# A two-layer gated cross-attention kernel: 64-row tiles for the short half of a contraction, row maxima head by head in four steps, and a re-ordered start

## The chip, the core and the metric

The kernel runs on one NeuronCore of a Trainium2 chip, in one launch. The metric is device time in microseconds, the median of three runs. One more execution was taken with the hardware profiler; every time of an instruction below is from that one. The engines are named as the profile names them: PE is the matrix engine (PEld its weight loads), DVE the vector engine, ACT the scalar engine, POOL GpSimd, SP the engine that issues most of the DMAs (SPq is its queue, ACTq the DMA issues of ACT).

## What is computed

```
x = x + tanh(g_xattn[0]) * cross_attention_0(layernorm(x), ctx, mask)   # Wq, Wkv, no biases
x = x + tanh(g_ffn[0])   * mixture_of_experts(layernorm(x))             # 8 experts, 2 per batch
x = x + tanh(g_xattn[1]) * cross_attention_1(layernorm(x), ctx)         # w_q, w_k, w_v, w_o with biases b_q, b_k, b_v, b_o
x = x + tanh(g_ffn[1])   * fixed_point_ffn(layernorm(x))
```

with x of 16 batches x 100 rows x 256, ctx of 16 x 361 x 192, and 16 heads of 16. In both attentions k and v are `ctx @ w`, a contraction over 192. The softmax subtracts each row's maximum over the 361 keys. All is f32; the products of q and k are made from bf16 pieces that are stacked along the contraction (96 rows for the maxima, 99 with the maxima themselves).

## The kernel before, in words

Everything stays in SBUF; each engine's program is written out by hand, with semaphores between engines. A layer of attention is a pipeline over batches. `step(layer, b)` on each engine holds the work of four batches at different stages: for batch b+2 the context is transposed (L783 the last 64 of the 192 columns, L789 the first 128), q and k are projected (L799, L805, L807) and cut into bf16 pieces (DVE L1204 to L1244, ACT L527 and L531, POOL L483), which SP spreads into `stack` by eight DMAs (L364); for batch b v is projected (L744, L745) and each pair of heads gets its score rows (`row_scores`, L851) and its row maxima (`row_max`, L1290); for batch b-1 the maxima are turned (L753, called `turn_max` below) and sent into `stack` by a DMA of ACT (L549), and then scores (L868), exponentials (L558) and weighted sums (L885) run in four chunks; for batch b-2 the sums are divided and, in layer 1, projected (L825, ACT L563, L834) and added to x (`add_to_x`).

A step in the middle of a layer has, in PE's order: v of key tiles 0 and 1, pair 0 of the rows, `turn_max`, the turn of xn, v of key tile 2, pair 1, context and q, pair 2, k for half 0 of the output columns, pair 3, scores of chunk 0, k for half 1, pair 4, scores 1, sums 0, pair 5, scores 2, sums 1, pair 6, scores 3, the turn of the sums, pair 7, sums 2 and 3. `rows_ps` has two banks, one for each head of a pair. PE may write pair i+1 only when DVE has reduced both heads of pair i. Steps 14 and 15 of a layer (the last two with rows) have nothing to project, so there pairs 1, 2 and 3 follow one another with nothing between.

The contraction over 192 is done as 128 rows (L744, L805) and then 65 rows (L745, L807): 64 columns of the context and one row of ones against a bias row, which is zero in layer 0. Each f32 matmul of the program is two instructions in the trace.

At the start ACT reads the first two batches of x, then the other fourteen; the statistics of those fourteen stand on DVE between step(0,-2) and step(0,-1), and so do a square root and a tanh on ACT.

## Time and profile before

| | |
|---|---|
| median of 3 runs | 947.88 us (947.73 to 948.45) |
| the profiled execution, its own time | 950.09 us |
| its span | 948.0 us, 21978 instructions |
| PE busy | 886.4 us (94%) |
| DVE busy | 630.2 us (66%) |
| ACT busy | 462.2 us (49%) |
| chain that ended last | PE 81%, DVE 12%, issue 3%, DMA 2% |
| chain by line | L851 10%, L885 9%, L868 8%, L744 5%, L745 4%, L805 4%, L807 4% |

Layer 0's attention takes the span up to about 300 us, the experts up to about 545 us, layer 1's attention up to about 830 us and the last feed-forward the rest. A busy engine isn't the bound by itself: what matters in each stretch is which engine the others wait for, and that is read from the chain of waits and the timeline.

### The profile page before, as it was taken

To read this page: it belongs to the slowest core of one execution; us is meant where nothing else is said; L and a number is where in the kernel's file an instruction comes from. 1 tells how busy PE (TensorE), PEld (TensorE's weight loads), DVE (VectorE), ACT (ScalarE), POOL (GpSimd) and SP (SyncE) were. 2 spreads that over 40 slices of the span, in tenths; PEclk is the share of its full clock that TensorE was granted. 3 is DMA by queue.
4 is the path that set the end of the run, shared out by engine and by line. 5 is a ranking of instruction groups with operands and counts; after the bars stand their busy time and mean duration, and the time that the engine had idled before them with its cause. 6 is when DMAs were issued, how large, how long until landed. Compare 5 with 4: busy or idle time off the path is not lost.

```text
span 948.0 us, 21978 instructions
## 1 busy us (share of the span) xinstructions
PE 886.4 (94%) x8507; PEld 666.4 (70%) x8507; DVE 630.2 (66%) x1359; ACT 462.2 (49%) x941; POOL 91.0 (10%) x73
## 2 busy tenths in 40 slices
PE   4689999999978999999999979999999998879996
PEld 3467777777756988889888857777777775546553
DVE  3668888788852533333333567888888886377997
ACT  2345767676634421111121326657566563467884
POOL 0101101010100000000000100100001000014442
PEclk9779999999988999999999979999999998889999
DMA  5576766666662734444453364466653643000001
GB/s 134 98 167 131 155 141 146 140 145 140 147 150 75 232 116 167 143 146 166 134 163 116 73 129 89 94 119 143 146 116 77 114 80 61 2 1 1 18 18 35
DMA packets 92937, 105.96 MB, mean 112 GB/s; under 512 B 9089, under 2 KB 84287, under 8 KB 92735
## 3 DMA queue, kind: packets, MB, share of 16 engines
q1 hardware_dynamic: 89519, 102.61, 45.3%
q10 hardware_dynamic: 3316, 1.95, 0.9%
q8 instruction: 69, 1.13, 0.5%
q14 instruction: 33, 0.27, 0.1%
HBM read 57.10 MB, written 1.64 MB: 62 GB/s over the span
## 4 chain that ended last, share of the span: by engine, by line
PE 81%; DVE 12%; issue 3%; DMA 2%; ACT 1%; DVEq 0%; POOL 0%; SPq 0%
PE st_ps L946 11%; PE rows_ps L851 10%; PE o_ps L885 9%; PE st_ps L868 8%; PE st_ps L931 6%; PE rows_ps L931 6%; PE st_ps L744 5%; PE st_ps L745 4%; PE a_ps L805 4%; PE a_ps L807 4%; PE o_ps L799 3%; DVE rowmax L1290 2%; PE a_ps L834 2%; DVE expert_w L1559 2%; DVE expert_w L1580 2%
## 5 line engine op out<-in xcount | busy, mean ns | idle before, releaser
L1290 DVE TENSOR_REDUCE rowmax<-rows_ps 100x2 f32<-100x722 f32 x256 | 232.4, 908 | 79.6 <-PE rows_ps L851 75.4
L558 ACT ACTIVATE probs<-st_ps 128x400 f32<-128x400 f32 (+1 forms) x384 | 164.8, 505 | 107.2 <-PE st_ps L868 106.7
L851 PE MATMUL rows_ps<-stack 96*128 96x361 bf16 x512 | 127.9, 333 | 19.5 <-DVE rowmax L1290 18.4
L483 POOL TENSOR_TENSOR parts<-krest,parts 128x722 bf16<-128x722 f32 x32 | 47.5, 1483 | 733.8 <-ACT parts L531 733.8
L946 PE MATMUL st_ps<-expert_w,stack 128*100 x512 | 115.9, 379 | 0.0
L868 PEld LDWEIGHTS st_ps<-stack 99*128 99x128 bf16 x1536 | 87.6, 102 | 24.3 <-DMA stack<-mT 4.8
L868 PE MATMUL st_ps<-stack 99*128 99x100 bf16 x1536 | 97.6, 214 | 4.4 <-DMA stack<-mT 4.0
L946 PEld LDWEIGHTS st_ps<-expert_w,stack 128*100 128x100 f32 x512 | 83.1, 167 | 22.2
L626 ACT ACTIVATE stack<-stack 128x800 f32<-128x800 f32 x32 | 27.8, 870 | 144.2 <-DVE stack L1351 144.2
L851 PEld LDWEIGHTS rows_ps<-stack 96*128 96x128 bf16 x512 | 40.7, 101 | 74.0 <-DVE rowmax L1290 49.9
L885 PE MATMUL o_ps<-probs,v 128*32 128x100 f32 (+1 forms) x3072 | 92.0, 258 | 0.0
L885 PEld LDWEIGHTS o_ps<-probs,v 128*32 128x32 f32 (+1 forms) x3072 | 66.7, 112 | 16.8 <-ACT probs L558 9.3
L502 ACT ACTIVATE v<-st_ps 128x256 f32<-128x256 f32 (+1 forms) x96 | 36.5, 383 | 55.1 <-PE st_ps L745 51.7
L744 PE MATMUL st_ps<-wv,ctxT 128*128 128x256 f32 (+1 forms) x192 | 62.1, 406 | 0.3 <-DVE x L1375 0.3
L745 PE MATMUL st_ps<-wv,ctxT 65*128 65x256 f32 (+1 forms) x192 | 60.0, 395 | 0.0
L1375 DVE SCALAR_TENSOR_TENSOR x<-st_ps,weight_all,x 100x256 f32<-100x256 f32 x32 | 15.5, 484 | 57.4 <-PE st_ps L946 57.1
L488 POOL TENSOR_TENSOR expert_w<-expert_w 128x400 f32<-128x400 f32 x32 | 42.1, 1317 | 112.7 <-ACT expert_w L695 112.7
L805 PE MATMUL a_ps<-ctxT,wk 128*128 128x361 f32 x128 | 52.9, 495 | 0.0
L976 PE MATMUL rows_ps<-xnT_all,expert_w 128*128 128x400 f32 x128 | 50.2, 517 | 2.0 <-ACT expert_w L679 2.0
L807 PE MATMUL a_ps<-ctxT,wk 65*128 65x361 f32 x128 | 50.1, 472 | 0.0
L531 ACT ACTIVATE parts<-krest 128x1444 bf16<-128x1444 f32 x32 | 45.5, 1422 | 7.2 <-DVE krest L1244 7.2
L695 ACT ACTIVATE expert_w<-expert_w,gelu_bias 128x400 f32<-128x400 f32 x64 | 36.6, 619 | 16.9 <-DVE expert_w L1559 16.9
(166 smaller groups left out, 1347.9 us busy)
## 6 DMA issues: line engine op xcount, KB each, us to landing
stack<-parts SPq DMA_DIRECT2D x256, 172.9 KB, 4.4
stack<-in_e_w SPq DMA_DIRECT2D x21, 1024.0 KB, 5.1
parts<-in_e_w SPq DMA_DIRECT2D x11, 1024.0 KB, 5.2
expert_w<-in_e_w SPq DMA_DIRECT2D x16, 512.0 KB, 5.0
context<-in_ctx SPq DMA_DIRECT2D x32, 192.0 KB, 3.7
context<-in_ctx SPq DMA_DIRECT2D x32, 78.8 KB, 3.7
expert_w<-in_f_w SPq DMA_DIRECT2D x2, 1024.0 KB, 6.8
out_x<-x SPq DMA_DIRECT2D x16, 100.0 KB
```

The costliest lines, as they stand in the source:

```text
L558: act.activation(probs[c % P_BUFS][0:rows, kt, :], st_ps[0:rows, kt, 0:CHUNK * S], ACT.Exp, scale=SCALE).then_inc(exp_done, 1)
L744: pe.matmul(st_ps[0:rows, kt, 0:C], ctxT[n % 2][:, 0, keys], wv[:, 0, :], start=True, stop=False)
L745: pe.matmul(st_ps[0:rows, kt, 0:C], ctxT[n % 2][0:LO + 1, 1, keys], wv[0:LO + 1, 1, :], start=False, stop=True).then_inc(v_ps, 1)
L805: pe.matmul(a_ps[:, g, 0:SC], wk[:, 0, g * 128:(g + 1) * 128], ctxT[n % 2][:, 0, :], start=True, stop=False)
L807: pe.matmul(a_ps[:, g, 0:SC], wk[0:LO + 1, 1, g * 128:(g + 1) * 128], ctxT[n % 2][0:LO + 1, 1, :], start=False, stop=True).then_inc(k_ps, 1)
L851: last = pe.matmul(rows_ps[:, j, 0:SC], stack[r][0:SROWS, of_head(h, 0, 128)], stack[r][0:SROWS, of_head(h, S, SC)], start=True, stop=True)
L868: last = pe.matmul(st_ps[:, kt, j * S:(j + 1) * S], stack[r][:, of_head(h, S + kt * KSTEP, 128)], stack[r][:, of_head(h, 0, S)], start=Tru ...
L885: last = pe.matmul(o_ps[j * VW:(j + 1) * VW, c * S:(c + 1) * S], v[n % 2][0:rows, kt, at:at + VW], probs[c % P_BUFS][0:rows, kt, j * S:(j ...
L931: last = pe.matmul(h_ps[j][:, half, (f % 4) * S:(f % 4 + 1) * S], w1[r][:, g, f * 128:(f + 1) * 128], xnT_all[:, g, b, 0:S], start=(g == 0 ...
L946: last = pe.matmul(y_ps, act_hid[j][:, f, :], w2[:, f, e, :], start=(f == 0), stop=(f == FT - 1))
L976: last = pe.matmul(rows_ps[:, f % H_BANKS, 0:N], f_w1[:, g, f * 128:(f + 1) * 128], xnT_all[:, g, QUAD * q:QUAD * (q + 1), 0:S], start=(g ...
L1290: dve.tensor_reduce(rowmax[:, i:NH:HG], rows_ps[0:S, :, 0:SC], AX.X, ALU.max).then_inc(rows_read, 1)
```

## The change

The lines of the new kernel are other lines; the parts are these.

1. **Row tiles.** The short half of the contraction is 64 rows and no more. Context columns 128 to 191 are loaded twice side by side (`CW = CC + LO`), so that their transpose fills partitions 0 to 63 and again 64 to 127, and `wk` and `wv` hold that half of the weights twice as well. One matmul of a pair then uses rows 0 to 63 of the array and the other rows 64 to 127, each into its own bank: for k the two halves of the output columns, for v key tiles 0 and 1. The v matmul of key tile 2 is alone, on rows 0 to 63. In the built program these 161 matmuls have a tile of 64 x 128 at row 0 (97 with one of the start) or 64 (64); the 96 transposes L783, before in a tile of 128 x 64, have the full tile.
2. **Biases of layer 1.** k's bias is added as ACT and DVE read k (two instructions for one on each), v's as ACT reads the turned output.
3. **Row maxima head by head** in steps 14 and 15 of each layer, and PE waits for the head whose bank it writes, not for the pair.
4. **DVE's order.** In layer 0 `add_to_x` stands in the next step, between row maxima, as it did in layer 1. `choose(0)`, which picks the experts of four batches, goes from the end of step 13 to behind the fourth pair of step 14, `send_choice(0)` on ACT from the front part of step 14 to its end, and ACT reads the logits.
5. **The start.** The first load of x has four batches (`SOON`), the second is issued later by ACT; step(0,-1) comes ahead of the second square root, of the tanh and of the masks.

```diff
-        context = sb("context", [128, 2, 3, CC])
+        CW = CC + LO
+        context = sb("context", [128, 2, 3, CW])
...
+                    sp.dma_start(context[:, p, 0:2, CC:CW], whole[:, :, HI:CC]).then_inc(ctx_in[p], 16)
+                    sp.dma_start(context[0:KEYS[2], p, 2, CC:CW], rest[:, HI:CC]).then_inc(ctx_in[p], 16)
...
+                    for g in range(G):
+                        last = act.activation(parts[n % 2][:, 0, g, S:SW], a_ps[:, g, 0:SC], ACT.Identity,
+                                              bias=bk1[:, g:g + 1])
...
+                    for g in range(G):
+                        last = act.activation(oT[:, g, :], a_ps[:, 1, g * S:(g + 1) * S], ACT.Identity,
+                                              bias=bv1[:, g:g + 1])
...
-                for part, batches in enumerate((slice(0, 2), slice(2, B))):
+                load_x(0, slice(0, SOON))
                 root(0)
                 act.wait_ge(wq_turned, 4)
...
+                load_x(1, slice(SOON, B))
...
                 step(0, -2)
+                step(0, -1)
                 root(1)
...
+                    for kt in tiles:
+                        rows, half = KEYS[kt], slice(kt % 2 * LO, (kt % 2 + 1) * LO)
+                        pe.matmul(st_ps[0:rows, kt, 0:C], ctxT[n % 2][half, 1, kt * KSTEP:kt * KSTEP + rows],
+                                  wv[half, 1, :], start=False, stop=True).then_inc(v_ps, 1)
...
+                    for g in range(G):
+                        if part == 0:
+                            pe.matmul(a_ps[:, g, 0:SC], wk[:, 0, g * 128:(g + 1) * 128], ctxT[n % 2][:, 0, :],
+                                      start=True, stop=False)
+                        else:
+                            half = slice(g * LO, (g + 1) * LO)
+                            pe.matmul(a_ps[:, g, 0:SC], wk[half, 1, g * 128:(g + 1) * 128], ctxT[n % 2][half, 1, :],
+                                      start=False, stop=True).then_inc(k_ps, 1)
...
-                    elif HEAD_PAIRS * n + i >= 1:
-                        pe.wait_ge(rows_read, HEAD_PAIRS * n + i)
...
+                        if NH * n + 2 * i + j >= 2 and not (n == B and i == 0):
+                            pe.wait_ge(rows_read, NH * n + 2 * i + j - 1)
...
+                    for g in range(G):
+                        last = dve.scalar_tensor_tensor(out=krest[:, g, :], in0=a_ps[:, g, 0:SC],
+                                                        scalar=bk1[:, g:g + 1], in1=parts[n % 2][:, 0, g, S:SW],
+                                                        op0=ALU.add, op1=ALU.subtract)
...
+                    if n % B in SINGLE:
+                        for j in range(2):
+                            h = i + j * HG
+                            dve.wait_ge(rows_made, NH * n + 2 * i + j + 1)
+                            dve.tensor_reduce(rowmax[:, h:h + 1], rows_ps[0:S, j, 0:SC], AX.X, ALU.max)\
+                                .then_inc(rows_read, 1)
...
-                    late = f - 1 if layer == 1 and f >= B + 1 else None
+                    late = f - 1 if finish and f > B * layer else None
```

On PE, from the front of a step in the middle of layer 0, before:

```order
L744 MATMUL st_ps<-wv,ctxT 128x256
L745 MATMUL st_ps<-wv,ctxT 128x256
L744 MATMUL st_ps<-wv,ctxT 128x256
L745 MATMUL st_ps<-wv,ctxT 128x256
L851 MATMUL rows_ps<-stack 128x361 x2
L753 MATMUL a_ps<-identb,mparts 48x100
L770 MATMUL o_ps<-ident,xn 128x100 x2
L744 MATMUL st_ps<-wv,ctxT 105x256
L745 MATMUL st_ps<-wv,ctxT 105x256
L851 MATMUL rows_ps<-stack 128x361 x2
```

and now (L771 and L775 are the two halves of v, L885 the score rows, L783 the turn of the maxima):

```order
L771 MATMUL st_ps<-wv,ctxT 128x256 x2
L775 MATMUL st_ps<-wv,ctxT 128x256 x2
L885 MATMUL rows_ps<-stack 128x361 x2
L783 MATMUL a_ps<-identb,mparts 48x100
L800 MATMUL o_ps<-ident,xn 128x100 x2
L771 MATMUL st_ps<-wv,ctxT 105x256
L775 MATMUL st_ps<-wv,ctxT 105x256
L885 MATMUL rows_ps<-stack 128x361 x2
```

The two 64-row matmuls of v now stand next to each other; those of k do so too, and both stand where only the second half of k stood, behind the scores of chunk 0.

On ACT, at the start, before:

```order
L531 ACTIVATE parts<-krest 128x4x361
L495 ACTIVATE rstd<-rstd 100x14
L643 ACT_TABLE_LOAD
L643 ACTIVATE tg<-expert_w 128x4
L508 ACTIVATE xnT<-o_ps 128x200
L518 ACTIVATE ctxT<-a_ps 64x361
L520 ACTIVATE ctxT<-a_ps 128x361
L527 ACTIVATE parts<-a_ps 128x2x361
```

and now:

```order
L548 ACTIVATE parts<-krest 128x4x361
L517 ACTIVATE xnT<-o_ps 128x200
L527 ACTIVATE ctxT<-a_ps 128x361
L529 ACTIVATE ctxT<-a_ps 128x361
L537 ACTIVATE parts<-a_ps 128x2x361
L548 ACTIVATE parts<-krest 128x4x361
L504 ACTIVATE rstd<-rstd 100x12
L669 ACT_TABLE_LOAD
L669 ACTIVATE tg<-expert_w 128x4
```

The whole of step(0,-1), from the read of xnT to the second cut of k, went ahead of the square root over the later batches and of the tanh.

On DVE, at the front of step 14 of layer 0, before (L1306 ends the maxima of step 13, L1317 to L1331 are `choose(0)`):

```order
L1306 TENSOR_TENSOR mparts<-mrest,mparts 100x16
L1317 TENSOR_REDUCE prob_sum<-prob 4x1
L1319 RECIPROCAL prob_sum<-prob_sum 4x1
L1321 TENSOR_SCALAR prob<-prob,prob_sum 4x8
L1323 MAX best<-prob 4x8
L1325 MAX_INDEX best_at<-best,prob 4x8
L1326 TENSOR_TENSOR pair_sum<-best 4x1
L1329 RECIPROCAL pair_sum<-pair_sum 4x1
L1331 TENSOR_SCALAR weight<-best,pair_sum,tg 4x2
L1290 TENSOR_REDUCE rowmax<-rows_ps 100x2 x7
```

and now (L1332 reduces one head; L1313 to L1323 add batch 11 to x):

```order
L1352 TENSOR_TENSOR mparts<-mrest,mparts 100x16
L1313 SCALAR_TENSOR_TENSOR x<-o,tg,x 100x256
L1332 TENSOR_REDUCE rowmax<-rows_ps 100x1 x2
L1319 BN_STATS stats<-x 100x6
L1332 TENSOR_REDUCE rowmax<-rows_ps 100x1 x2
L1321 BN_AGGR mv_now<-stats 100x2
L1323 TENSOR_SCALAR mv<-mv_now 100x2
L1332 TENSOR_REDUCE rowmax<-rows_ps 100x1 x4
L1366 TENSOR_REDUCE prob_sum<-prob 4x1
```

`choose(0)` is behind eight single maxima now, and the maxima of one pair are two instructions.

## Rows read from the trace of the kernel before

**Rows 1.** Stretches: start:end, length, busy (count) of PE, PEld, DVE, ACT, POOL; PE clock, DMA, GB/s
```profile
277.90:294.10 16.20, 12.77 (x173) 8.72 (x171) 9.30 (x19) 6.68 (x16) 0.00 (x0) 0.79 0.11 29
...
599.50:785.30 185.80, 185.13 (x2294) 136.59 (x2293) 158.70 (x324) 117.00 (x261) 16.07 (x11) 1.00 0.55 111
```
**Rows 2.** The chain of waits in one layer-0 step: start us, us, what
```profile
131.78 0.63 PE st_ps L744 x2
132.41 0.43 PE st_ps L745 x2
...
135.76 0.31 PE a_ps L783 x3
136.07 0.31 PE a_ps L789 x3
...
137.27 0.31 PE rows_ps L851 x2
...
138.19 0.61 PE a_ps L807 x2
...
141.77 0.66 PE o_ps L885 x24
142.43 0.41 PE rows_ps L851 x2
```
**Rows 3.** Timeline of the same step: start us, us, engine, line [idle before, releaser]
```profile
133.67 8.36 SPq L364 DMA_DIRECT2D stack<-parts  x8
...
140.91 0.21 DVE L1231 COPY parts<-parts 128x200 bf16<-128x200 bf16 x1
...
141.27 0.91 DVE L1290 TENSOR_REDUCE rowmax<-rows_ps 100x2 f32<-100x722 f32 x1
...
142.07 1.10 SPq L349 DMA_DIRECT2D context<-in_ctx  x1
142.10 0.90 DVE L1244 TENSOR_TENSOR krest<-a_ps,parts 128x722 f32<-128x722 f32 x1
```
**Rows 4.** Timeline of DVE in a layer-1 step
```profile
662.87 1.43 DVE L1304 CAST mparts<-mrest 100x16 bf16<-100x16 f32 x1
```
**Rows 5.** Groups by line: xcount | busy us, mean ns | idle before, releasers
```profile
L1375 DVE SCALAR_TENSOR_TENSOR x<-st_ps,weight_all,x 100x256 f32<-100x256 f32 x32 | 15.5, 484 | 57.4 <-PE st_ps L946 57.1
...
L563 ACT ACTIVATE expert_w<-a_ps 128x200 f32<-128x200 f32 x16 | 5.5, 345 | 5.9 <-PE a_ps L825 5.9
```
**Rows 6.** Timeline of the start
```profile
11.21 0.47 PE L1091 MATMUL st_ps<-ident,expert_w 128*128 128x128 f32 x1 [4.28 <-DMA expert_w<-in_Wkv]
...
22.91 1.41 ACT L531 ACTIVATE parts<-krest 128x1444 bf16<-128x1444 f32 x1 [0.98 <-DVE krest L1244]
...
23.23 4.67 DVE L1464 BATCH_NORM_STATS2 expert_w<-x 100x6 f32<-100x256 f32 x14
...
31.09 2.03 PE L799 MATMUL o_ps<-xnT,wq 128*128 128x100 f32 x8 [7.33 <-ACT xnT L508]
...
39.33 0.90 DVE L1290 TENSOR_REDUCE rowmax<-rows_ps 100x2 f32<-100x722 f32 x1
```
**Rows 7.** Timeline of PE in step 14 of layer 1, and at the layer's end
```profile
785.31 0.23 PE L753 MATMUL a_ps<-identb,mparts 100*48 100x100 bf16 x1
...
789.39 0.48 PE L851 MATMUL rows_ps<-stack 96*128 96x361 bf16 x2 [1.01 <-DVE rowmax L1290]
789.71 0.70 PE L868 MATMUL st_ps<-stack 99*128 99x100 bf16 x12
...
791.52 1.21 PE L868 MATMUL st_ps<-stack 99*128 99x100 bf16 x12
...
820.23 0.20 PE L753 MATMUL a_ps<-identb,mparts 100*48 100x100 bf16 x1 [0.61 <-DVE expert_w L1263]
...
823.30 0.71 PE L868 MATMUL st_ps<-stack 99*128 99x100 bf16 x12 [1.33 <-DMA stack<-mT]
```
**Rows 8.** Timeline of DVE in step 14 of layer 0
```profile
262.17 0.89 DVE L1290 TENSOR_REDUCE rowmax<-rows_ps 100x2 f32<-100x722 f32 x1
```

More of the change, by code:

```diff
@@ L587, in step @@
                         max_rows(m)
-                    if s == 14 and layer == 0:
-                        send_choice(0)
                     if project:
@@ L595, in step @@
                         read_v(b, 2)
+                    if s == 13 and layer == 0:
+                        act.wait_ge(logits_ps, 1)
+                        act.activation(logits[0][:], o_ps[0:SIZE[0], 0:E], ACT.Copy).then_inc(logits_read, 1)
                     if project:
@@ L612, in step @@
                         read_oT(f)
+                    if s == 14 and layer == 0:
+                        send_choice(0)
                     if s == 7:
@@ L643, in _ @@
                 act.activation(tg[:], gates, ACT.Tanh).then_inc(weights_made, 1)
-                for b in range(-1, B + 1):
+                for b in range(B + 1):
                     step(0, b)
@@ L1392, in step @@
                     if late is not None:
-                        read_out(late)
+                        if layer == 1:
+                            read_out(late)
                         add_to_x(late, 1)
@@ L1411, in step @@
                         row_max(b, 2)
+                    if s == 13 and layer == 0:
+                        find_top(0)
                     if project:
@@ L1424, in step @@
                         repeat_q(n)
+                    if s == 14 and layer == 0:
+                        choose(0)
                     if rows:
@@ L1438, in step @@
                         row_max(b, 7)
-                    if finish and layer == 0:
-                        add_to_x(f, 1)
                     for piece in range(4):
@@ L1443, in step @@
                             cut_max(b, piece)
-                        if finish and layer == 0 and piece + 2 < 5:
-                            add_to_x(f, piece + 2)
+                    if layer == 0 and s == B + 1:
+                        for piece in range(1, 5):
+                            add_to_x(f, piece)
                     if s == 7:
                         add_eps(2 + 4 * layer, x_steps, 4 * (B * layer + FIRST))
-                    if s == 13 and layer == 0:
-                        choose(0)
                 dve.wait_ge(mask_in, 16)
@@ L1494, in _ @@
                 dve.tensor_copy(fb1[:], st_ps[:, 2, E * FT:E * FT + FT]).then_inc(biases_made, 1)
-                for b in range(-1, B + 1):
+                step(0, -1)
+                invert(1)
+                mask_rows(1)
+                for b in range(B + 1):
                     step(0, b)
```

147 lines of the change are left out of this document (75 added, 72 removed).

## The prediction

> **What bounds the kernel now.** I read the busy shares of long stretches first. In the middle of layer 1 (and likewise of layer 0) PE is busy for 185.13 of 185.80 us at a granted clock of 1.00, its 2.4 GHz [rows 1]: what is saved on PE there can come back one for one. In the last two steps of a layer it is not: 12.77 of 16.20 us at a mean clock of 0.79 [rows 1]. Then the chain of waits through one step shows PE's price list. A pair of score rows takes 0.31 us, a 65-row v matmul 0.43, a 65-row k matmul 0.61 [rows 2]. The timeline of the same step shows how near DVE is: it ends its last copy at 141.12 and begins the next maximum at 141.27, so between pairs 3 and 4 it has 0.15 us to spare, and from 141.27 on maximum, krest and the next maximum follow with no gap [rows 3]. So a step has two parts: from the scores of chunk 3 round to pair 2 PE sets the time, from pair 2 to pair 6 DVE does, PE being late by 0.15 us at most. In the last two steps pairs 1 to 3 are a ping-pong: PE sits 1.01 us idle before each pair, waiting for the maxima of the pair before [rows 7]. At the start the second projection of q waits 7.33 us for ACT's read of xnT [rows 6].
>
> **Row tiles, steps 0 to 13.** For v two tails of 0.43 become one if the array runs them side by side: -0.43. For k -0.61 on PE, but DVE takes only the 0.15 it can be early; I count -0.12. Such a stretch costs on entering and leaving. Rows on that: sums in four 32-column tiles are followed by a pair of score rows of 0.41 in place of 0.31, so leaving costs 0.10, and where an f32 matmul follows, 0.63 in place of 0.43, so up to 0.20 [rows 2]. Entering and leaving together are then bounded by 0 and 0.30, and I take 0.10: the nearest thing to a lone 64-row tile is the last-64-column transposes in a 64-column tile, whose three take 0.31 as the three full ones behind them do, with no price for either change [rows 2]. The tile of v's key tile 2 has nothing to overlap and pays as well. PE's part: -0.43 + 0.10 + 0.10 = -0.23. With DVE's part -0.35 a step. Does it reach the end? The turn of the maxima stands behind v and waits for DVE's cuts; in layer 1 one cut lasts 1.43 us, from 662.87 to 664.30 [rows 4], beside the POOL subtraction that began at the same time, and layer 0 gets that order. PE comes there 1.6 us later in layer 1, and in layer 0 after some 0.1 us of margin that moving `add_to_x` out from between the cuts gives; so the gain holds. 13 steps x 0.35 = 4.5 us in layer 0. Whether the array does run f32 tails side by side no row shows; for column tiles one does: 24 f32 matmuls of 100 columns in 0.66 us [rows 2] are 0.027 each, while a 256-column one takes 0.43/2, so 0.08 for 100 columns; three run at once.
>
> The Trainium skill, TensorEngine Tiling (Array Packing), Key Properties, says that changing the tiling mode drains TensorE. The rows show 0.10 to 0.20 for leaving column tiles and none for the 64-column transposes, so the rule holds for one and not visibly for the other; by it the price would be the full 0.30, a rival below.
>
> **Layer 1 pays for the bias.** The turned output is read by two ACT instructions in place of one of 0.345 us [rows 5] while PE waits: estimated +0.08 (half the columns save some 0.1 of each, and two back-to-back ones overlap a little). krest becomes two operations with a per-partition scalar; one such of 256 columns takes 0.484 [rows 5], of 361 by its columns about 0.59, two overlapping 1.10 for 0.90 [rows 3]: +0.20 in the part that DVE bounds. Between 0 (if DVE finds room) and 0.28 together; I take 0.28. A layer-1 step then gains 0.35 - 0.28 = 0.07; 13 steps, -1. Two k tails between the experts, where PE alone counts: 2 x (0.61 - 0.10), -1.
>
> **Covers.** Two more DMAs for each context cost 1.10 us of SP each [rows 3]; SP's step is 8.36 for the stack, 2.2 for context and about 1 for an expert's weights, so 13.8 of 15.3, hidden by SP's idle time; were it gone, the stack of a batch would come later, which has over 4 us of margin. Wider ACT reads of the context keep their 361 columns. Ten loads in place of eight ahead of layer 1 have the experts' 200 us as cover. `add_to_x` moves into gaps that DVE has before pairs 0 and 1.
>
> **The last two steps.** A maximum of 361 columns should take (0.90 - 0.15)/2 + 0.15 = 0.53 us, and PE fills one bank while DVE reads the other; per bank 0.53 + 0.05 + 0.32 for the matmul + 0.04, so a pair costs 0.95, not 1.49. Pairs 1 to 3 are two such distances: -1.1, and the scores of chunk 0 needn't wait for the last maximum. In layer 1 that brings them from 789.71 to 788.6; the DMA of the maxima allows 785.31 + 3.07 = 788.4 (from 820.23 to 823.30, where PE did wait for it) [rows 7], just enough. Four steps: -1.3 and -0.9 in layer 0 (in the first `choose` also no longer holds back the first maximum, which began at 262.17 [rows 8], right behind it; in the second the weights' DMA, issued later, may take some back), -1.05 and -1.3 in layer 1: -4.5. Their v tails give 4 x 0.23 = -0.9, and the turn of the maxima of batch 15 comes 0.4 earlier, since nothing stands between its cuts: together -1.3. The clock is a rival's matter.
>
> **The start.** ACT ends step(0,-2) at 22.91 + 1.41 = 24.3, yet PE gets the next xnT only at 31.09 [rows 6], after the statistics of fourteen batches, root and tanh. With the new order PE's q starts about 24.7. What then counts is DVE: twelve batches of statistics for fourteen (4.0 for 4.67 us), then step(0,-1) of 2.3 us, krest, ACT's cut and its square root, masks: first maximum at about 34.2, not 39.33 [rows 6], so -5.1. Wkv arrived at 11.21 with 1.4 MB of x (14 x 100 x 256 x 4) beside it; that load is now issued some 8 us later, so Wkv comes 1.5 to 3 us sooner. But the stack of batch 0 needs four DMA issues of 1.05 and about 4.4 to land, from 24: not before 32.5. I take -6, between -3 (only the order's gain, partly eaten) and -7.5.
>
> **Sum.** -6 - 4.5 - 1 - 1 - 4.5 - 1.3 = -18.3. The profiled execution's own time was 950.09 us (span 948.0 and 2.1 around it), 2.2 above the median; it becomes 931.8, and the median 947.88 becomes 929.6, say 930.
>
> **Rivals.**
> (a) The tiles overlap, but each stretch costs 0.30. PE's part is -0.43 + 0.60 = +0.17 a step: layer 0 13 x 0.05 = +0.7, layer 1 13 x 0.33 = +4.3, experts -0.6, last steps' v +0.7; with -6 and -4.9 the sum is -5.8: 942. For it: the 0.41 and 0.63. Against: the transposes.
> (b) Slower: the 64-row tiles of an f32 matmul run one after the other and each stretch costs 0.30. Then +0.60 on PE's part and +0.2 at pair 4: 13 x 0.8 + 13 x 1.08 + 0.6 + 4 x 0.6 = +27, less 10.9: about +16, 964. It decides from 0.42 us a step on. For it: no row of row tiles. Against: the column tiles run at once.
> (c) The clock stays up in the last two steps. It falls only after the ping-pong (the scores take 0.70 at 789.71 and 1.21 at 791.52 [rows 7]), and stays down for about 5 us, in which PE does 2.5 us less. With pairs half as far apart that might not happen: up to 4 x 2.5 us, half of it -5 to -8: 923. The Trainium skill, TensorE: Matmul & The Clock Gate, Practical, advises against idle gaps between bursts of matmuls; here the row that shows it is the 0.79 of rows 1.
> (d) The start gives 3 only, bound by DMAs: 933, within the forecast's range.
>
> **Chances.** The forecast with (d) 0.58, (c) 0.20, (a) 0.16, (b) 0.06. The forecast's own range is 924 to 936. To leave out no more than two in ten I take 918 to 942. A change under 0.2% (1.9 us) couldn't be told from none; only between (a) and (b) does it end there: same 0.03; slower 0.07; faster 0.90.
>
> **What would show it.** Right: k's two 64-row matmuls take about 0.6 to 0.7 us together, v's about 0.5; a layer-0 step lasts 15.0 us and a layer-1 step 16.6; first maximum near 33 us; pairs 1 to 3 of the last steps 0.95 apart. Wrong: k's tails at 1.2 us, weight loads standing alone before and after them, layer-1 steps longer than 16.65 with PE waiting for DVE at pairs 5 and 6, or SP's stack DMAs late.

## The result and the profile after

The changed kernel takes 943.82 us in the median of six runs (938.79 to 945.44); the kernel before took 948.08 in the runs beside it (946.52 to 948.95). The ratio is 0.9947, with a 95% interval of 0.9923 to 0.9971: faster, by 4.3 us (0.5%). Forecast were 930 us and a range of 918 to 942. The sign was right and the size was not: 14 us of the 18 expected didn't come. 942 was rival (a)'s number; how much of that is luck is worked out below.

The profiled execution took 945.44 us, its span is 943.5. First the page: busy time (share of the span, instructions), and TensorE's granted clock in 40 slices, in tenths.

```profile
PE 883.8 (94%) x8507; PEld 630.6 (67%) x8507; DVE 642.5 (68%) x1402; ACT 463.4 (49%) x974; POOL 91.1 (10%) x73
...
PEclk9789999999978999999999969999999999999999
```

PE is busy for 883.8 us (886.4 before). The whole change, biases and clock included, took 2.6 us off it, where the tails that now run beside another would make 33, 32 x (0.43 + 0.61). The clock has three dips: at the start, where layer 0 ends, and where layer 1 starts. Stretches of the changed kernel (start:end, length, busy us and count of PE, PEld, DVE, ACT, POOL, then clock, DMA share, GB/s), the first two of which answer to [rows 1]:

```profile
270.79:286.75 15.96, 13.61 (x171) 8.82 (x170) 9.69 (x27) 6.46 (x17) 0.00 (x0) 0.79 0.27 84
596.20:786.62 190.42, 185.31 (x2295) 124.51 (x2294) 160.74 (x335) 119.25 (x284) 16.08 (x11) 1.00 0.55 113
...
37.00:66.40 29.40, 24.99 (x221) 15.07 (x219) 20.04 (x39) 12.51 (x25) 2.93 (x2) 0.77 0.75 160
558.60:579.20 20.60, 19.52 (x199) 12.55 (x198) 12.72 (x23) 11.18 (x25) 1.46 (x1) 0.79 0.36 77
```

Between the same two instructions (turns of the maxima of batches 2 and 13 of layer 1) the kernel before needed 185.80 us [rows 1], the changed one 190.42: the middle of layer 1 has become slower by 4.6 us with the same PE busy time, at full clock.

A ledger of the two profiled executions, by the time at which PE turns the maxima of a batch (the one transpose that every step has; line 753 before, 783 after). "0 to 1" is the stretch from the turn for batch 0 to that for batch 1.

| stretch | before | after | difference | forecast |
|---|---|---|---|---|
| start to layer 0, turn 0 | 55.0 | 48.0 | -7.0 | -6 |
| layer 0, 0 to 1 | 17.7 | 18.4 | +0.7 | 0 |
| layer 0, 1 to 13 | 188.1 | 187.4 | -0.7 | -4.5 |
| layer 0, 13 to 15 | 33.3 | 33.0 | -0.3 | about -3 |
| experts, to turn 0 of layer 1 | 270.7 | 271.9 | +1.1 | -1 |
| layer 1, 0 to 1 | 18.0 | 20.6 | +2.6 | 0 |
| layer 1, 1 to 13 | 202.5 | 207.4 | +4.9 | -1 |
| layer 1, 13 to 15 | 34.9 | 29.5 | -5.5 | about -3 |
| rest | 127.8 | 127.4 | -0.3 | 0 |

Now one layer-0 step of the changed kernel, timeline of PE (start us, us, instruction, idle before and its releaser), which answers to [rows 2]:

```profile
125.12 1.13 PE L771 MATMUL st_ps<-wv,ctxT 128*128 128x256 f32 x4
126.18 0.70 PE L775 MATMUL st_ps<-wv,ctxT 64*128 64x256 f32 x4
126.81 0.48 PE L885 MATMUL rows_ps<-stack 96*128 96x361 bf16 x2
127.22 0.22 PE L783 MATMUL a_ps<-identb,mparts 100*48 100x100 bf16 x1
...
127.61 0.60 PE L771 MATMUL st_ps<-wv,ctxT 128*105 128x256 f32 x2
128.14 0.68 PE L775 MATMUL st_ps<-wv,ctxT 64*105 64x256 f32 x2
128.75 0.48 PE L885 MATMUL rows_ps<-stack 96*128 96x361 bf16 x2
129.07 0.48 PE L813 MATMUL a_ps<-ident,context 128*128 128x128 f32 x3
...
132.45 0.70 PE L901 MATMUL st_ps<-stack 99*128 99x100 bf16 x12
133.08 0.88 PE L841 MATMUL a_ps<-ctxT,wk 64*128 64x361 f32 x4
133.93 0.47 PE L885 MATMUL rows_ps<-stack 96*128 96x361 bf16 x2
```

Read by distances between starts, since ends are modelled. Both v tails together: 126.18 to 126.81, 0.63. The lone v tail: 128.14 to 128.75, 0.61 (0.43 before). Both k tails: 133.08 to 133.93, 0.85 (two of 0.61 before). So the tiles do run side by side, and each stretch pays 0.20, 0.18 and 0.24 us from its first start to the next score row. It pays also in front: the full-array matmuls ahead of the lone tail take 127.61 to 128.14, 0.53, for 0.44 where that tail is not a tile (e1), and the scores ahead of k's 132.45 to 133.08, 0.63, for 0.54 where k has no tiles (129.82 to 130.36 in e2). So some 0.09 comes before the first tile. Behind the stretch there is next to nothing: the score pair takes 0.32 behind the lone tail and 0.31 behind k's, as elsewhere. The 0.41 of the pair behind v's two tails (126.81 to 127.22) is no price of the tiles either, since it is 0.40 in e2 and e11, where v has none: the turn of the maxima waits there for DVE. The prediction, and the expectations of e1 to e5 after it, have the split otherwise: 0.20 on entering and 0.10 on leaving, seen at the score pair. That comes of a chain whose pieces run from end to end; by starts the pair behind the 32-column sums takes 0.32 before the change as well (142.36 to 142.68). The total of about 0.30 is the same.

PE's weight loads show part of how it comes about (columns as above):

```profile
126.18 0.30 PEld L775 LDWEIGHTS st_ps<-wv,ctxT 64*128 64x128 f32 x4 [0.33 <-issue]
126.81 0.11 PEld L885 LDWEIGHTS rows_ps<-stack 96*128 96x128 bf16 x2 [0.33 <-issue]
```

Each load starts with its matmuls, at 126.18 and 126.81, after 0.33 us in which nothing that the profile shows held it up. Elsewhere the next weights are loaded while a matmul runs. The Trainium skill (TensorEngine Tiling (Array Packing), Key Properties) says that changing the tiling mode drains TensorE; these two rows agree.

### The profile page after: what moved, and what is told of

It reads as the page before. It is cut to its first block, busy times and chain, and to the rows that moved or that the text cites. A ratio compares the mean times of both kernels' runs of the same rounds, so it can differ in the third digit from the quotient of the medians.

```text
span 943.5 us, 22289 instructions
## 1 busy us (share of the span) xinstructions
PE 883.8 (94%) x8507; PEld 630.6 (67%) x8507; DVE 642.5 (68%) x1402; ACT 463.4 (49%) x974; POOL 91.1 (10%) x73
## 4 chain that ended last, share of the span: by engine, by line
PE 72%; DVE 14%; ACT 6%; issue 4%; DMA 2%; DVEq 0%; SPq 0%; POOL 0%; ACTq 0%
PE st_ps L979 11%; PE rows_ps L885 9%; PE o_ps L918 6%; PE st_ps L901 6%; PE st_ps L964 6%; PE rows_ps L964 6%; PE st_ps L771 5%; PE st_ps L775 4%; DVE rowmax L1336 4%; PE o_ps L829 3%; PE a_ps L837 3%; DVE expert_w L1605 2%; PE a_ps L841 2%; DVE expert_w L1626 2%; ACT probs L575 2%
## 5 line engine op out<-in xcount | busy, mean ns | idle before, releaser
L1336 DVE TENSOR_REDUCE rowmax<-rows_ps 100x2 f32<-100x722 f32 x224 | 203.4, 908 | 53.7 <-PE rows_ps L885 53.2
L885 PE MATMUL rows_ps<-stack 96*128 96x361 bf16 x512 | 129.0, 332 | 21.2 <-DVE rowmax L1336 12.9
L901 PEld LDWEIGHTS st_ps<-stack 99*128 99x128 bf16 x1536 | 85.3, 100 | 28.6 <-DMA stack<-mT 6.9
L885 PEld LDWEIGHTS rows_ps<-stack 96*128 96x128 bf16 x512 | 34.6, 101 | 96.0 <-DVE rowmax L1336 49.3
L511 ACT ACTIVATE v<-st_ps 128x256 f32<-128x256 f32 (+1 forms) x96 | 33.5, 383 | 61.4 <-PE st_ps L775 61.4
L771 PE MATMUL st_ps<-wv,ctxT 128*128 128x256 f32 (+1 forms) x192 | 57.0, 407 | 0.8 <-DVE x L1424 0.8
L837 PE MATMUL a_ps<-ctxT,wk 128*128 128x361 f32 x128 | 48.0, 499 | 0.0
L775 PE MATMUL st_ps<-wv,ctxT 64*128 64x256 f32 (+1 forms) x192 | 46.2, 442 | 0.0
L1400 DVE TENSOR_TENSOR stack<-rows_ps,eb 128x800 f32<-128x800 f32 x16 | 15.9, 991 | 42.2 <-PE rows_ps L964 41.1
```

What stands on the lines that cost most here:

```text
L771: pe.matmul(st_ps[0:rows, kt, 0:C], ctxT[n % 2][:, 0, kt * KSTEP:kt * KSTEP + rows], wv[:, 0, :], start=True, stop=False)
L775: pe.matmul(st_ps[0:rows, kt, 0:C], ctxT[n % 2][half, 1, kt * KSTEP:kt * KSTEP + rows], wv[half, 1, :], start=False, stop=True).then_inc(v ...
L837: pe.matmul(a_ps[:, g, 0:SC], wk[:, 0, g * 128:(g + 1) * 128], ctxT[n % 2][:, 0, :], start=True, stop=False)
L885: pe.matmul(rows_ps[:, j, 0:SC], stack[r][0:SROWS, of_head(h, 0, 128)], stack[r][0:SROWS, of_head(h, S, SC)], start=True, stop=True).then_ ...
L901: last = pe.matmul(st_ps[:, kt, j * S:(j + 1) * S], stack[r][:, of_head(h, S + kt * KSTEP, 128)], stack[r][:, of_head(h, 0, S)], start=Tru ...
L1336: dve.tensor_reduce(rowmax[:, i:NH:HG], rows_ps[0:S, :, 0:SC], AX.X, ALU.max).then_inc(rows_read, 2)
```

## The experiments

Periods, below, are the distance from one turn of the maxima to the next in the steps 1 to 7 of layer 0 and 2 to 7 of layer 1, where the steps repeat within 0.02 us; in the kernel before they are 15.33 and 16.65, in the changed one 15.20 and 16.95. Each ratio is to the kernel before on the same chip.

### e1: the lone v tail on the full array

```diff
+                        if kt == 2:
+                            half, w = slice(0, 128), padded["v"]   # rows 64 to 127 are zero
                         pe.matmul(..., ctxT[n % 2][half, 1, ...], w[half, :], start=False, stop=True)
```

> The changed kernel, but the tail of v's key tile 2, which stood alone in a row-tile stretch, is a full-array matmul over 128 rows whose lower 64 weight rows are zero. Theory A (every stretch of row tiles costs 0.20 us on entering and 0.10 on leaving): the tail takes 0.43 instead of 0.61, the score pair behind it 0.31 instead of 0.41, so 0.28 less in each of 32 steps wherever PE sets the time; layer-1 step 16.95 -> 16.67, layer-0 step 15.19 -> 14.9 to 15.1 (DVE may hold it); total 943.8 -> 935 to 938. Rival B (the step is held by DVE or ACT and PE's saving turns into waits): 942 to 944, layer-1 step stays above 16.9. Rival C (64-row f32 matmuls are slow in themselves, with no price for changing): the tail still falls to 0.43, but the score pair behind it stays at 0.41, so 0.18 a step and 938 to 940.

Measured: 927.89 us (924.04 to 932.14), ratio to before 0.9786 (0.9755 to 0.9818). Periods 14.92 and 16.67: -0.28 in both, to 0.01 what theory A says. Timeline of PE:

```profile
121.68 0.70 PE L785 MATMUL st_ps<-wv,ctxT 64*128 64x256 f32 x4
...
123.11 0.60 PE L779 MATMUL st_ps<-wv,ctxT 128*105 128x256 f32 x2
123.55 0.59 PE L785 MATMUL st_ps<-padded_v,ctxT 128*105 128x256 f32 x2
123.98 0.47 PE L895 MATMUL rows_ps<-stack 96*128 96x361 bf16 x2
124.29 0.47 PE L823 MATMUL a_ps<-ident,context 128*128 128x128 f32 x3
```

The tail takes 0.43 again, with twice as many rows as it needs. B is out: the saving shows in full. C is out too: 0.18 isn't enough. The other 0.10 came back, but not where theory A put it: the matmuls ahead of the tail went from 0.53 to 0.44, the score pair behind it only from 0.32 to 0.31. But the total fell by 16 us, and 32 x 0.28 is 9. The other 7 came where the first steps are (0 to 1: 15.0 for 18.4 in layer 0, 16.3 for 20.6 in layer 1). That has nothing to do with the tail: from 9 us ahead of turn 0 to turn 1 the granted clock was 0.86 and 0.87 in e1's profiled execution, and 0.75 and 0.77 in the changed kernel's; e9, e10 and e12 take this up.

### e2: no row tiles

```diff
-                        rows, half = KEYS[kt], slice(kt % 2 * LO, (kt % 2 + 1) * LO)
+                        rows, half = KEYS[kt], slice(0, 128)
-                            half = slice(g * LO, (g + 1) * LO)
+                            half = slice(0, 128)
```

> The changed kernel with no row tile at all: all tails of k and v over 128 rows with zero rows below; orders, biases, single maxima and start as in the changed kernel. Theory A (0.30 a stretch, two tails side by side): against the changed kernel the lone tail gives 0.28 back, v's pair costs 0.13 more, k's pair 0.31 more, so +0.16 a step where PE bounds: layer-1 step about 17.1, layer-0 step about 15.2 to 15.35, the two k tails between the experts +0.6; total 945 to 949. By the prediction's price of 0.10 a stretch the tiles would be worth 0.35 a step and this would be 954 to 957.

Measured: 938.76 us (933.42 to 940.97), ratio 0.9897 (0.9867 to 0.9928). The periods, 15.34 and 17.09, are A's: +0.14 on the changed kernel. The total missed all that was expected: it is not 1 to 5 us above the changed kernel but 5 below it, at a mean clock of 0.976 to 0.983 against 0.963 to 0.972. So the row tiles, all three stretches together, are worth 0.14 a step, and something of several us that isn't in the periods moves from kernel to kernel. The clock, by these means, is what differs; e9, e10 and e12 test it.

### e5: k's two tails apart

```diff
                     if project:
-                        project_k(n, 1)
+                        project_k(n, 2)      # the tail of half 0
                     if rows:
                         row_scores(b, 4)
+                    if project:
+                        project_k(n, 3)      # the tail of half 1
```

> The changed kernel, but k's two tails stand apart in the steps, with the score pair 4 between them: two stretches, nothing to overlap. Theory A (0.20 in, 0.10 out for each stretch, overlap worth 0.61): +0.91 on PE in each of 28 steps with k; in layer 1 all of it, in layer 0 at least 0.7 of it: total 943.8 -> 964 to 970; each tail with x2 takes about 0.95 modelled, and the score pairs behind both have 0.41. If a stretch cost only 0.10 in all: +0.71 a step, 959 to 964. If tiles did not overlap at all (price only, no gain): +0.30 a step, 950 to 953.

Measured: 964.73 us (964.29 to 965.72), ratio 1.0174 (1.0148 to 1.0200), in the range of A. Timeline of PE and of its weight loads:

```profile
124.25 0.87 PE L841 MATMUL a_ps<-ctxT,wk 64*128 64x361 f32 x2
...
125.10 0.47 PE L885 MATMUL rows_ps<-stack 96*128 96x361 bf16 x2
...
125.50 0.29 PEld L841 LDWEIGHTS a_ps<-ctxT,wk 64*128 64x128 f32 x2 [0.30 <-issue]
125.50 0.87 PE L841 MATMUL a_ps<-ctxT,wk 64*128 64x361 f32 x2
...
126.30 0.56 PEld L901 LDWEIGHTS st_ps<-stack 99*128 99x128 bf16 x12 [0.51 <-issue]
```

One tail alone takes 0.85, as both together did: the overlap is complete, and the 0.24 over a full-array tail is price. The second costs 0.80, and the pair between them takes 0.40 for 0.31, the 0.09 ahead of a stretch. The periods rose by 1.02 and 1.07, 0.11 to 0.16 more than 0.61 + 0.30; what that rest is I haven't found.

### e4: pairs of maxima in the last steps

```diff
-        SINGLE = (B - 2, B - 1)
+        SINGLE = ()
```

> The changed kernel with maxima by pairs in the last two steps too, as in the kernel before. Theory D (single maxima give about 1 us in each of four steps, and in layer 1 leave the clock at 2.4 GHz through step 14, worth 2.3 us more): slower by 4 to 7 us, 947 to 951, with the 1.2 GHz stretch back at step 14 of layer 1. Rival E (the clock in that step has nothing to do with the maxima): slower by 2 to 4.5, 946 to 948, and the fast stretch stays.

Measured: 947.31 us (941.30 to 952.44, 12 runs), ratio 0.9993 (0.9971 to 1.0014), so 3.5 us slower than the changed kernel by the medians. As a total that lies in D's range and in E's, as a difference in E's and half a us short of D's, with runs of this one kernel 11 us apart. In its profile the step from turn 13 to turn 14 of layer 1 takes 18.43, as before (18.31), and 14.95 in the changed kernel's, which fits D. One profile of each would not be enough. But among the eleven profiles without discarded matmuls (those of e9, e10 and e12 to e14 have them, below) the three with maxima by pairs (before, e3, e4) have 17.74 to 18.43 us for this step and the eight with single maxima 14.95 to 17.13; in layer 0 it is 17.41 to 18.84 against 14.25 to 17.22. So D holds in that these steps are shorter with single maxima; how much of it is the clock, e14 tells.

### e3: the kernel before with the new start

```diff
+                load_x(0, slice(0, SOON))
                 root(0)
...
+                load_x(1, slice(SOON, B))
...
                 step(0, -2)
+                step(0, -1)
                 root(1)
```

> The kernel before with the new order of the start alone (four batches of x first, the rest of x issued after Wq is read, the stage -1 ahead of the second square root). Theory H (the start alone gives the 6 to 7 us by which the changed kernel leads at its first turn of the maxima, 48.0 against 55.0, and nothing later takes it back): first turn at 48 to 49, total 941 to 943. Rival I (later waits take it back): first turn at 48 to 49, total 945 or more.

Measured: 942.03 us (940.05 to 943.70), ratio 0.9940 (0.9921 to 0.9960); first turn at 47.1. H holds. It is also the whole gain of the changed kernel: with the start alone the kernel is at 942.0, with everything else added at 943.8.

### e6, e7: the biases of layer 1

```diff
# e6, k without its bias
-                    for g in range(G):
-                        last = dve.scalar_tensor_tensor(out=krest[:, g, :], ..., scalar=bk1[:, g:g + 1], ...)
+                    dve.tensor_tensor(krest[:], a_ps[:, :, 0:SC], parts[n % 2][:, 0, :, S:SW], ALU.subtract)
# e7, v's bias folded into b_o: bo1 += b_v w_o, once
-                    for g in range(G):
-                        last = act.activation(oT[:, g, :], ..., ACT.Identity, bias=bv1[:, g:g + 1])
+                    act.activation(oT..., a_ps[:, 1, 0:G * S], ACT.Copy)
```

> The changed kernel without k's bias in layer 1: the same number is added to every key of a query, so the softmax over the keys doesn't see it, and the output stays the reference's; ACT reads k once (as in layer 0), krest is one operation without a scalar. Theory F (the bias costs time where DVE or ACT bounds a layer-1 step): the period 16.95 falls by 0.15 to 0.25, the 0.15 us that the second chunk of scores waited for ACT's exponentials going with it; total 2 to 4 us less than the changed kernel's 943.8. Rival G (PE covers both, the bias is free): period 16.9 or more, total within 1.5 of it.

> The changed kernel with v's bias in layer 1 taken out of the steps: b_v times w_o is worked out once on PE and added to b_o, so ACT reads the turned output in one operation. Theory F: PE's wait of 0.20 us for ACT ahead of the output projection goes, layer-1 period 16.95 -> 16.75, total 2 to 3.5 us less than the changed kernel's 943.8. Rival G: another wait takes its place, period 16.9, within 1.5 of it.

Measured: e6 936.27 us (933.03 to 940.59), ratio 0.9879 (0.9845 to 0.9912); e7 942.85 us (931.76 to 944.45), ratio 0.9922 (0.9878 to 0.9967). The totals scatter too much to tell; the periods don't: 16.77 and 16.71, so k's bias costs 0.18 a step and v's 0.24, theory F for both. The rows behind them, from a layer-1 step of the changed kernel:

```profile
603.05 1.03 ACT L542 ACTIVATE parts<-a_ps,bk 128x361 bf16<-128x361 f32 x2
...
604.39 1.08 DVE L1281 SCALAR_TENSOR_TENSOR krest<-a_ps,bk,parts 128x361 f32<-128x361 f32 x2
...
609.58 0.59 ACT L581 ACTIVATE expert_w<-a_ps,bv 128x100 f32<-128x100 f32 x2
...
610.22 1.11 PE L868 MATMUL a_ps<-expert_w 128*100 128x256 f32 x4 [0.20 <-ACT expert_w L581]
```

The two reads of the turned output take ACT 0.59 where one took 0.345 [rows 5], and PE waits 0.20 for the second. krest has grown from 0.90 [rows 3] to 1.08 on DVE. k's first part is two reads of ACT, 1.03 together where e11 has one of 0.79, a term that the prediction did not have; which of the two makes k's 0.18 was not tested.

### e8: all three together

> The changed kernel with the lone v tail on the full array over zero rows, without k's bias and with v's bias folded into b_o. If the three gains add: layer-1 period 16.95 - 0.28 - 0.2 - 0.2 = 16.3 (before: 16.65), layer-0 period 14.92; total 927.9 - 5 to 6 = 922 to 924. If the bias is free: 927 to 929.

Measured: 925.78 us (920.75 to 929.70), ratio 0.9783 (0.9759 to 0.9806). Periods 14.92 and 16.24: the three gains add to 0.01 (16.95 - 0.28 - 0.18 - 0.24 = 16.25). The total, 2 us above what was expected, is hardly below e1's.

### e11: v's pair on the full array too

```diff
-                        if kt == 2:
-                            half, w = slice(0, 128), padded["v"]
+                        half, w = slice(0, 128), padded["v"]
```

> The version of e8 with v's pair of tails on the full array too: only k's two tails are row tiles. Theory A (a stretch costs 0.30, two v tails save 0.43): +0.13 in each step, layer-0 period 14.92 -> 15.05, layer-1 period 16.24 -> 16.37, total +3 to 4 on e8's 925.8, which its spread may hide. Rival L (beyond its 0.30 a stretch holds something else up, as the steps with early turns suggest, where the changed kernel loses 0.64 and not 0.31 in layer 1): those steps, now 17.03, stay or fall.

Measured: 924.52 us (923.63 to 926.43), ratio 0.9754 (0.9733 to 0.9776). Periods 15.05 and 16.37: +0.13, A's number again. The total doesn't show it: it is 1.3 us below e8's, at a mean clock of 0.977 to 0.980 against 0.968 to 0.977. L is out, but its question has an answer here. Steps with an early turn are those in which DVE also normalises one of the first four batches for the feed-forward (`xe`) and PE turns it. Such a step costs 0.79 more than its neighbours wherever k is tiled (17.16 for 16.37 here, 17.75 for 16.95 in the changed kernel), and 0.46 to 0.50 where it isn't (17.11 for 16.65 before, 17.59 for 17.09 in e2). Timeline of such a step in e11, DVE and PE:

```profile
706.25 0.40 DVE L1226 TENSOR_SCALAR xe<-x,mv,rstd 100x256 f32<-100x256 f32 x1
706.48 0.47 PE L884 MATMUL rows_ps<-stack 96*128 96x361 bf16 x2
...
707.32 0.21 DVE L1272 COPY parts<-parts 128x200 bf16<-128x200 bf16 x1
...
707.44 0.91 DVE L1339 TENSOR_REDUCE rowmax<-rows_ps 100x2 f32<-100x722 f32 x1
708.26 0.90 DVE L1285 TENSOR_TENSOR krest<-a_ps,parts 128x722 f32<-128x722 f32 x1
708.41 0.48 PE L884 MATMUL rows_ps<-stack 96*128 96x361 bf16 x2 [0.27 <-DVE rowmax L1339]
```

The scores of pair 4 are there from 706.48 + 0.47 on, but DVE, which had `xe` to make ahead of the cuts of q, is still at those and begins the maximum at 707.44; PE then waits 0.27 for it. What k's tiles save, 0.29 a step, is lost in full in those steps.

### e9, e10, e12: discarded matmuls where PE waits

```diff
+                def keep_busy(count, kt, read):
+                    pe.wait_ge(v_made, read)
+                    for _ in range(count):
+                        pe.matmul(st_ps[:, kt, 0:112], ident[:], ident[:, 0:112], start=True, stop=True)
...
                     if rows:
                         row_scores(b, 4)
+                    if first:
+                        keep_busy(4, 2, 3 * b + 3)
```

A discarded matmul is one whose result nobody reads. e9 is e8 with them, e10 the changed kernel, e12 the kernel before.

> The version with all three gains of e8, and discarded matmuls (112 columns, f32, into a bank that is read by then) where PE waited for DVE or for the maxima's DMA: four behind each of pairs 4 to 6 in the first step of each layer, two ahead of pairs 2 and 3 in the last two steps, six ahead of the last scores. Theory J (the clock falls to 1.2 GHz after such waits, and the fall costs 3 us at the start of each layer and 2 to 3 in a last step, when it comes): the step from the first to the second turn of the maxima is 15.0 to 15.4 in layer 0 in every run, in layer 1 16.3 to 16.6, the last steps about 15; total 925.8 -> 915 to 921, and the spread of the runs is under 4 us (it was 9). Rival K (the clock falls anyway, or the discarded matmuls hold up the score pairs by as much): 924 to 930, the spread as before.

> The changed kernel with the same discarded matmuls. Theory J: 943.8 -> 932 to 938: first periods 15.3 (18.42 in its profiled run) and 17.0 (20.57), so that of the 14 us by which the prediction was too low some 3 to 8 are the clock's in the first steps and the last. Rival K: 942 to 947.

> The kernel before with discarded matmuls at the same places as in e10 (four, not two, ahead of pairs 2 and 3 of the last two steps, since the wait there is 1.01 us). Theory M (before loses about as much to the clock as the changed kernel): 948 -> 932 to 936, so that at a held clock the change is worth 5 to 9 us (927.4 against it): 6 to 7 of the start, 4 to 5 of the last steps, less 4 to 5 in the steps of layer 1. Theory N (the changed kernel loses more to the clock than the kernel before does): 938 to 944, and the change at a held clock would be worth 11 to 16.

Measured: e9 914.39 us (910.15 to 916.64), ratio 0.9620 (0.9594 to 0.9646); e10 927.37 us (923.28 to 928.05), ratio 0.9765 (0.9742 to 0.9787); e12 927.41 us (925.93 to 931.25), ratio 0.9782 (0.9756 to 0.9808). All three gained more than any theory had. Not all of J came true for e9: its first steps, 14.93 and 16.06, are below what J gave, but its runs lie 6.5 us apart, not under 4, and two of its last steps take 17.12 and 18.06, not about 15. The periods of all three in the middle of the layers are those of the kernels that they come from, to 0.01 (but for one near the start of layer 0 in e9 and e10, which is 0.6 longer). What has changed is the first steps: in the changed kernel PE waited like this in the first step (timeline of PE):

```profile
38.63 0.47 PE L885 MATMUL rows_ps<-stack 96*128 96x361 bf16 x2 [0.52 <-DVE rowmax L1336]
40.23 0.48 PE L885 MATMUL rows_ps<-stack 96*128 96x361 bf16 x2 [1.14 <-DVE rowmax L1336]
41.86 0.78 PE L885 MATMUL rows_ps<-stack 96*128 96x361 bf16 x2 [1.15 <-DVE rowmax L1336]
43.72 0.79 PE L885 MATMUL rows_ps<-stack 96*128 96x361 bf16 x2 [1.07 <-DVE rowmax L1336]
```

After two such waits in a row the same two matmuls take 0.78 for 0.48: 1.2 GHz for 2.4. The same place in e10:

```profile
40.26 0.48 PE L885 MATMUL rows_ps<-stack 96*128 96x361 bf16 x2 [0.26 <-DVE rowmax L1354]
40.58 1.04 PE L1045 MATMUL st_ps<-ident 128*128 128x112 f32 x8
41.89 0.48 PE L885 MATMUL rows_ps<-stack 96*128 96x361 bf16 x2 [0.27 <-DVE rowmax L1354]
...
43.45 0.48 PE L885 MATMUL rows_ps<-stack 96*128 96x361 bf16 x2 [0.20 <-DVE rowmax L1354]
```

The discarded matmuls take 1.04 of the wait and leave 0.20 to 0.27; the pairs come at the pace of DVE as before (1.63 apart), and stay at 0.48. The clock (columns as in the stretches above) of e10's first steps is 1.00 where the changed kernel's was 0.77 and 0.79:

```profile
35.00:61.00 26.00, 24.22 (x256) 16.14 (x254) 21.50 (x42) 12.41 (x26) 2.93 (x2) 1.00 0.78 160
546.40:563.00 16.60, 15.55 (x198) 9.89 (x198) 12.56 (x23) 11.19 (x25) 1.46 (x1) 1.00 0.56 110
```

The layer-1 stretch from turn 0 to turn 1, 20.60 us there, is 16.60 here. It is not these two profiles alone. From 9 us ahead of turn 0 to turn 1, in either layer, the mean granted clock is 0.75 to 0.93 in each of the eleven profiles without discarded matmuls and 1.00 in each of the five with them; between turns 1 and 13, where the periods repeat, it is 1.00 in all sixteen. The Trainium skill (TensorE: Matmul & The Clock Gate, A second HAM failure mode) tells of a kernel whose throughput fell because TensorE idled briefly between groups of matmuls; the rows at 40.23 and 41.86 are such a case.

And the main finding: with these waits filled, before and after can't be told apart, 927.41 and 927.37, where M had 5 to 9 us between them. The ratios, 0.9782 and 0.9765, and their intervals leave room for the changed kernel to be some 5 us faster or 1 to 2 slower. Nor is the clock held throughout: its mean is 0.989 to 0.994 in e10's runs and 0.985 to 0.992 in e12's, and in the profiled executions e10 had 0.89 in the last two steps of layer 0 where e12 had 1.00.

### e13, e14: the last steps at a held clock

e13 puts four discarded matmuls ahead of the first scores of the last two steps; e14 is e9 with `SINGLE = ()` and four ahead of pairs 2 and 3.

> The version of e9 with four more discarded matmuls ahead of the first scores of the last two steps, where PE waited 0.67 and 0.82 us for the maxima's DMA and the clock fell to 1.2 GHz behind that. Theory J (the wait makes the clock fall): the last steps but one, 17.12 and 18.06, become 15 to 16, total 914.4 -> 908 to 912. Rival K (it falls for what stands ahead of it): no change, 912 to 916.

> The version of e9 with maxima by pairs in the last two steps and four discarded matmuls, not two, ahead of pairs 2 and 3. If single maxima are worth only their spacing (0.95 to 1.17 for 1.49 between pairs), this is 3 to 5 us slower than e9, 917 to 920. If what they brought was the clock alone, 912 to 916.

Measured: e13 913.84 us (912.30 to 918.16), ratio 0.9624 (0.9600 to 0.9648); e14 914.89 us (913.64 to 918.97), ratio 0.9646 (0.9622 to 0.9670). Neither total can be told from e9's, and e14's is 0.5 us above it by the medians, where 3 to 5 were expected if the spacing counted. The profiled executions tell more, since in e13's and e14's the granted clock is 1.00 in the last two steps of both layers. From turn 13 to turn 15 they take 28.10 and 29.41 us in e13, with single maxima, and 28.63 and 30.23 in e14, with pairs (e13 also has four more discarded matmuls in each step). So at 2.4 GHz single maxima are worth 0.5 and 0.8 us, 1.3 together and not 4.5, and most of e4's 3.5 was clock. In e9 the clock still fell in a last step, behind a wait for the DMA of the maxima (timeline of PE):

```profile
249.64 0.71 PE L901 MATMUL st_ps<-stack 99*128 99x100 bf16 x12 [0.82 <-DMA stack<-mT]
...
250.64 1.30 PE L901 MATMUL st_ps<-stack 99*128 99x100 bf16 x12
```

In e13's profile the steps that were 17.12 and 18.06 are 14.21 and 15.32, as J says, but its experts' stretch is 3.6 us longer than e9's (268.6 for 265.0), and the total is the same. The place is the last scores of layer 0, behind turn 15 (timeline of PE):

```profile
280.62 1.18 PE L901 MATMUL st_ps<-stack 99*128 99x100 bf16 x12 [2.29 <-DMA stack<-mT]
```

In spite of the six discarded matmuls ahead of them PE waits 2.29 us for the DMA of the maxima, and from 280.2 to 287.0 the granted clock is 0.50, which costs up to 3.4 us. In e9, e10 and e14 that wait is 1.65, 2.01 and 1.70 us and the scores behind it take 0.71. So J holds for the steps that it names; the total, with the clock falling elsewhere, stays undecided.

## Why the prediction was off

**The price of a row-tile stretch** is the step that failed. The prediction took 0.10, by the 64-column transposes, between bounds of 0 and 0.30; it measures 0.28 for the lone tail (e1), 0.30 for v's pair (e11: 0.43 - 0.13) and 0.32 for k's (e2 less e11: 0.61 - 0.29). The upper bound of 0.30 was the measured price, though 0.09 of it comes ahead of the tiles and nothing at the score pair behind them; it had been read off the rows of the very matmuls beside which the tiles would stand [rows 2]. The choice of the nearest row was wrong. Those transposes use all 128 rows of the array, which is no row tile, and so say nothing of one. The parts are: v's pair -0.13, the lone tail +0.28, k's pair -0.29, together -0.14 for the -0.35 forecast (periods 15.20 for 15.33). **v's bias** is the second term that was mis-sized: in layer 1 the biases add 0.18 + 0.24 = 0.42, not 0.20 + 0.08 = 0.28, as ACT's two reads take 0.245 more than one and not 0.08; -0.14 + 0.42 = +0.28, measured +0.30, where -0.07 was forecast. And in the steps with early turns, four in each layer, k's saving ends in a wait for DVE. Twelve periods of each layer come to -0.7 and +4.9 us, against -4.5 and -1: 9.6 of the 14. Of the rest, 3.3 are in the first steps and 2.1 in the experts' stretch, less 1.0 by which the start gave more than forecast.

**Overlap**: right. Forecast 0.6 to 0.7 for k's pair and about 0.5 for v's; it was 0.85 and 0.63, and the difference is the price.

**k's tiles and DVE**: the prediction let only 0.12 of k's saving through, as DVE had 0.15 to spare. Outside the early-turn steps nearly all of it came through: 0.29 in the period (15.34 without tiles, 15.05 with k's alone), of 0.34 by PE's rows (scores, tails and pair together take 1.79 for 2.13). The bound of 0.15 us, read at one gap of DVE, was too tight; which other slack DVE took up there I did not follow.

**The start**: right, by the steps that it gave. First maximum at 32.48 us (forecast 33 to 34.2, before 39.33 [rows 6]); e3 alone is worth 5.8 us, forecast 6. The stack's DMA did hold the first scores up, as the prediction weighed, but only by 1.03 us.

**The covers**: SP's two added DMAs a context show in no wait of a step.

**The last two steps**: the sum for them was right in the profiled executions (-5.8 for -5.8), for the wrong reason. Timeline of PE in step 14 of layer 1, which answers to [rows 7]:

```profile
787.99 0.48 PE L885 MATMUL rows_ps<-stack 96*128 96x361 bf16 x2
788.95 0.77 PE L885 MATMUL rows_ps<-stack 96*128 96x361 bf16 x2 [0.47 <-DVE rowmax L1332]
790.12 0.77 PE L885 MATMUL rows_ps<-stack 96*128 96x361 bf16 x2 [0.40 <-DVE rowmax L1332]
790.80 0.71 PE L901 MATMUL st_ps<-stack 99*128 99x100 bf16 x12
```

Pair 2 comes 0.96 after pair 1, as forecast. Pair 3 comes another 1.17 after it, because DVE has something else to do between the maxima of pairs 1 and 2 (timeline of DVE):

```profile
789.25 0.17 DVE L1321 BATCH_NORM_AGGREGATE mv_now<-stats 100x2 f32<-100x6 f32 x1
789.46 0.17 DVE L1323 TENSOR_SCALAR mv<-mv_now 100x2 f32<-100x2 f32 x1
789.53 1.92 DVE L1332 TENSOR_REDUCE rowmax<-rows_ps 100x1 f32<-100x361 f32 x4
```

The scores of chunk 0 begin at 790.80, 4.18 us after the turn at 786.62; before it was 4.40 (789.71 after 785.31, [rows 7]). The single maxima and the lone v tail together brought 0.2 us there, not 1.1: from pair 1 on it is 0.5 (2.81 for 3.29), and the tail ahead of pair 1 takes 0.3 back. What made this step 3.4 us shorter than before is mostly that the clock stayed up behind it (scores of 0.70 for the 1.21 of [rows 7]); in e12, with pairs and the clock up, the step takes 15.47 for 18.31, so the clock is 2.8 of it. In layer 0 it fell, and the two steps gave 0.3. Rival (c) was thus half right, in one step of four.

**The clock elsewhere** was in neither the sum nor a rival. Filling the waits gave the kernel before 21 us (e12) and the changed one 16 (e10), with the periods unchanged: that much at least the clock had cost them, a good part of it where the first step of a layer waits for DVE. It varies from run to run by some us, and in the profiled execution of the changed kernel the first steps lost 3.3 us more to it than before. The experts' +1.1 holds some of it too; its k tails should have given -0.6.

Rival (a), with 942 and a chance of 0.16, had the mechanism: tiles side by side, at 0.30 a stretch. It had +4.3 for layer 1 (4.9) and +0.7 for layer 0 (-0.7, since more of k's saving came through). That its total comes within 2 us is partly luck, as it knew nothing of the first steps' 3.3 either. The weight was put on the lower end of a cost that no row had shown, and that cost comes three times in each step, 96 times in all. The sign of the whole was right only by the start: with the start alone (e3) the ratio is 0.9940, with everything 0.9947.

## What to carry to other kernels

Where no row shows a cost, take it from the row of the same kind of change, not from the cheapest one: a tile of rows is not a tile of columns. Where a saving of half a microsecond is bought with a change of the array's tiling, one stretch must hold at least two tiles; a lone small matmul is cheaper on the full array over zero rows (e1: -0.28 us in each of 32 steps). And before the gain of an edit is looked for in totals, look at where PE waits around 1 us several times in a row: filling those waits with discarded matmuls took 11 to 21 us off three kernels here, more than the whole change did, 11 of them in the best version (e9, 914.39 us, ratio 0.962, with e13 and e14 not to be told from it).

## What the runs showed of the hardware

- A stretch of 64-row tiles of f32 matmuls costs 0.28 to 0.32 us: some 0.09 ahead of its first tile, 0.18 to 0.24 up to the matmul that follows, and next to nothing (0.01) at that one. Inside, two f32 matmuls of 361 columns run in the time of one (0.85 for one alone and for two).
- A pair of score matmuls takes 0.78 us at the 1.2 GHz level and 0.48 at 2.4, and the level changed behind two waits of 1.14 and 1.15 us; with 1.04 us of each filled, and 0.20 to 0.27 left idle, it stayed at 2.4 GHz, in the first steps of all five profiles with discarded matmuls and of none of the eleven without.
- Two kernels whose times differ by 4 us can be indistinguishable once such waits are filled (927.37 and 927.41), and one that gained 0.14 us a step from row tiles (the changed kernel beside e2) was 5 us slower in the median.
